# A PSUM bank for each batch of the first scores, chunk by chunk, and two weight statistics moved on VectorE

### What is the reference?

```python
h = jnp.maximum(_layernorm(x, axis=-1), 0.0)            # x: 64 x 128 x 384
for l in range(2):
    m_left = jnp.einsum('bsh,oh->bso', h, W_left[l])
    m_right = jnp.einsum('bsh,oh->bso', h, W_right[l])
    u_left = jnp.einsum('bih,bjh->bij', h, m_left) / temper
    u_right = jnp.einsum('bih,bjh->bij', h, m_right) / temper
    u = u_left * adj_tri + u_left * diag_mask + u_right * jnp.swapaxes(adj_tri, 1, 2)
    delta_exp_u = jnp.exp(u) * adj
    attention = delta_exp_u / (jnp.sum(delta_exp_u, axis=2, keepdims=True) + 1e-10)
    h_lin = jnp.einsum('bsh,oh->bso', h, W_lin[l]) + b_lin[l]
    ctx = jnp.matmul(attention, h_lin)
    h = jax.nn.relu(_layer_norm(ctx, ln_a[l], ln_b[l]))
out = x + h
```

### Which lines change?

The first scores (turn 0) get one PSUM bank per batch, banks 3 to 6, in place of one bank per pair. TensorE goes through them chunk by chunk, all four batches of a chunk before the next chunk. The contexts of turn 0, which use banks 3 to 6 too, wait until the scores of their bank were read. On VectorE, `linear_low(0, 3)` moves behind `score_add(0, 0)`. Of the three `weight_statistics` of turn 1, the two that stood between the statistics of contexts 1 and 2 go to other places: one behind `project(1, 2)`, one behind `linear_sum(1, 0)`.

```diff
+        def score_columns(t, u, b):
+            if t == 0:
+                return bank[:, 3 + b, 0:2 * S]
+            first = units(t)[u][0]
+            return score_bank(t, u)[:, (b - first) * 2 * S:(b - first + 1) * 2 * S]
+
+        def score_sides(t, u):
+            if t == 0:
+                first, end = units(t)[u]
+                return bank[:, 3 + first:3 + end, 0:2 * S].rearrange("p b (m i) -> p b m i", m=2)
+            return score_bank(t, u).rearrange("p (b m i) -> p b m i", m=2, i=128)
...
             def first_scores():
-                for u in range(PAIRS):
-                    pe.wait_ge(linear_full, 3 + u)
-                    for c in range(CH - 1):
-                        pe.wait_ge(project_lo, blocks_done(0, CH + c))
-                        score_part(0, u, 2 * u, c)
-                pe.wait_ge(project_lo, blocks_done(0, BLOCKS - 1))
-                for u in range(PAIRS):
-                    score_part(0, u, 2 * u, CH - 1)
-                for u in range(PAIRS):
-                    for c in range(CH):
-                        mm = score_part(0, u, 2 * u + 1, c)
-                    mm.then_inc(score_mm, 1)
+                for c in range(CH):
+                    pe.wait_ge(project_lo, blocks_done(0, CH + c))
+                    for b in range(GROUP):
+                        if c == 0:
+                            pe.wait_ge(linear_full, b + 1)
+                        mm = score_part(0, b // 2, b, c)
+                        if c == CH - 1 and b % 2:
+                            mm.then_inc(score_mm, 1)
...
                     if b < 2:
-                        pe.wait_ge(linear_full, GROUP * t + (b + 1 if t == 0 else b + 3))
+                        if t == 0:
+                            pe.wait_ge(score_sum, 1)
+                        else:
+                            pe.wait_ge(linear_full, GROUP * t + b + 3)
                     else:
-                        pe.wait_ge(score_sum, PAIRS * t + b - 1)
+                        pe.wait_ge(score_sum, PAIRS if t == 0 else PAIRS * t + b - 1)
...
             linear_low(0, 2)
-            linear_low(0, 3)
             x_moved_low(0)
             x_moved_low(1)
             dve.wait_ge(vec_loaded, VECS)
             score_mask(0, 0)
             x_moved_low(2)
             score_add(0, 0)
+            linear_low(0, 3)
             exponent_mask(0, 0)
...
                 context_stats(t - 1, 0)
                 context_stats(t - 1, 1)
-                if t == 1:
-                    weight_statistics(len(WEIGHTS) - 1, 0, 2)
-                else:
+                if t > 1:
                     project(t, 0)
                 context_stats(t - 1, 2)
                 context_stats(t - 1, 3)
                 context_moments(t - 1, 0, GROUP)
                 if t == 1:
                     project(t, 2)
+                    weight_statistics(len(WEIGHTS) - 1, 0, 1)
                 else:
                     project(t, 1)
                     bias_statistics()
...
                 linear_sum(t, 0)
-                if t > 1:
+                if t == 1:
+                    weight_statistics(len(WEIGHTS) - 1, 1, 2)
+                else:
                     bias_low()
                 linear_low(t, 0)
```

More of the change, by code:

```diff
@@ L508, in score_part @@
             def score_part(t, u, b, c):
-                first = units(t)[u][0]
                 for i, (hs, ns) in enumerate(PASSES):
-                    mm = pe.matmul(score_bank(t, u)[:, (b - first) * 2 * S:(b - first + 1) * 2 * S],
+                    mm = pe.matmul(score_columns(t, u, b),
                                    hT[group_of(t)][hs][:, c, b * S:(b + 1) * S],
@@ L1028, in score_mask @@
                     dve.wait_ge(mask_made, g + 1)
-                side = score_bank(t, u).rearrange("p (b m i) -> p b m i", m=2, i=128)
+                side = score_sides(t, u)
                 dve.copy_predicated(out=side[:, :, 0, :], mask=tri[:, :].bitcast(mybir.dt.uint32).unsqueeze(1)
```

### What does the profiler show before the change?

One profiled execution on the slowest core, in us unless ns is written; L12 is line 12 of the kernel. 1 busy time (PEld: TensorE's weight loads), 2 busy tenths in 40 slices (PEclk: granted clock), 3 DMA queues, 4 the chain that ended last, 5 costly groups with the idle time before them and its releaser, 6 DMA issues.

```text
span 117.7 us, 1891 instructions; the slowest of 8 cores (116.7 to 117.7 us)
## 1 busy us (share of the span) xinstructions
PE 109.9 (93%) x639; PEld 99.5 (85%) x639; DVE 96.2 (82%) x233; ACT 61.8 (53%) x131; POOL 30.6 (26%) x55
## 2 busy tenths in 40 slices
PE   6989999999999999999999999999999999999900
PEld 6968987788988878899988888999999999999600
DVE  0777599998976989978796999966989999688790
ACT  5243649995525625237993253329975232734640
POOL 6054000595000560680000307700021100013170
PEclk9999999999999999999999999999999999999995
DMA  3999996563897640162000002700000030300304
GB/s 93 197 235 264 339 168 140 184 163 74 191 239 176 123 58 1 44 169 54 0 0 6 0 0 68 176 23 0 3 6 0 0 134 2 138 0 0 134 3 134
DMA packets 12089, 11.00 MB, mean 93 GB/s; under 512 B 2064, under 2 KB 11728, under 8 KB 12080
## 3 DMA queue, kind: packets, MB, share of 16 engines
q1 hardware_dynamic: 11088, 9.61, 32.1%
q0 software_dynamic: 704, 1.08, 4.0%
q10 hardware_dynamic: 288, 0.20, 0.5%
HBM read 6.95 MB, written 1.57 MB: 72 GB/s over the span
## 4 chain that ended last, share of the span: by engine, by line
PE 86%; DMA 5%; DVE 3%; SPq 1%; issue 1%; POOL 1%; ACT 0%; DVEq 0%; ACTq 0%
PE bank L387 43%; PE bank L454 17%; PE bank L512 15%; PE bank L582 7%; DMA x_in<-in_x_dram 5%; PE bank L462 2%; PE bank L362 1%; SPq L301 1%; SPq L293 1%; DVE bank L1137 1%; DVE x_bn L929 0%; POOL c_root L1391 0%; DVE bank L1126 0%; DVE z L949 0%; DVE w L922 0%
## 5 line engine op out<-in xcount | busy, mean ns | idle before, releaser
L387 PE MATMUL bank<-hT,w 128*128 128x512 f32 (+1 forms) x270 | 52.5, 350 | 0.0
L387 PEld LDWEIGHTS bank<-hT,w 128*128 128x128 f32 x270 | 43.6, 188 | 6.9 <-DVE w L877 0.3
L721 ACT ACTIVATE nT<-bank 128x512 fp32r<-128x512 f32 (+1 forms) x30 | 15.1, 509 | 16.8 <-PE bank L387 16.8
L454 PE MATMUL bank<-w,hT 128*128 128x384 f32 x117 | 22.1, 337 | 0.0
L454 PEld LDWEIGHTS bank<-w,hT 128*128 128x128 f32 x117 | 20.0, 188 | 0.4 <-ACT hT L669 0.2
L512 PE MATMUL bank<-nT,hT 128*128 128x256 f32 x144 | 19.1, 285 | 0.0
L512 PEld LDWEIGHTS bank<-nT,hT 128*128 128x128 f32 x144 | 18.2, 191 | 0.7 <-DVE nT L993 0.4
L993 DVE TENSOR_TENSOR nT<-bank,nT 128x512 fp32r<-128x512 f32 (+1 forms) x30 | 16.7, 572 | 2.2 <-ACT nT L721 2.2
L727 ACT ACTIVATE h_lin<-lin_full 128x384 fp32r<-128x384 f32 x15 | 7.5, 518 | 10.6 <-DVE lin_full L1001 10.6
L1391 POOL TENSOR_TENSOR c_root<-c_square,half_pow 128x2 f32<-128x2 f32 (+1 forms) x5 | 3.5, 704 | 28.7 <-ACT hT_full L741 28.7
L1386 POOL DMA_DIRECT2D hT_full<-z_blocks x16 | 8.7, 554 | 8.5 <-DVE z_blocks L981 8.5
(11 more groups left out here) (92 smaller groups left out, 128.5 us busy)
## 6 DMA issues: line engine op xcount, KB each, us to landing
x_in<-in_x_dram SPq DMA_DIRECT2D x8, 192.0 KB, 6.9
hT_full<-z_blocks SPq DMA_DIRECT2D x26, 48.0 KB, 2.1
w_raw<-in_L_gnn_W_left_dram SPq DMA_DIRECT2D x2, 576.0 KB, 6.9
w_raw<-in_L_gnn_W_right_dram SPq DMA_DIRECT2D x2, 576.0 KB, 8.6
out_dram<-z SPq DMA_DIRECT2D x3, 384.0 KB, 2.8
hT_full<-z_blocks POOLq DMA_DIRECT2D x22, 48.0 KB, 2.1
w_raw<-_L_gnn_W_lin_turned_dram SPq DMA_DIRECT2D x3, 192.0 KB, 5.3
w_raw<-_L_gnn_W_lin_turned_dram SPq DMA_DIRECT2D x1, 576.0 KB, 11.0
```

The costliest lines, as they stand in the source:

```text
L387: mm = pe.matmul(project_bank(k, first, end), w[ws][:, layer, m, o, c * 128:(c + 1) * 128], hT[g][hs][:, o, first * S:end * S], start=(ope ...
L454: mm = pe.matmul(linear_bank(t, b)[:, 0:H], hT[g][hs][:, c, b * S:(b + 1) * S], w[ws][:, layer, LIN, c, :], start=(i == 0 and not own_bias ...
L721: act.activation(nT[HI][:, c, first:end, m, :], project_bank(k, first, end).rearrange("p (b i) -> p b i", i=S), ACT.Copy).then_inc(project ...
```

### What were the times without the change?

| what | value |
|---|---|
| median of 3 executions | 119.66 us (119.59 to 119.75) |
| the profiled execution | 119.47 us |
| span of its slowest core | 117.7 us |
| spans of all eight cores | 116.7 to 117.7 us |
| TensorE matmul busy | 109.9 us, 93% |
| VectorE busy | 96.2 us, 82% |
| ScalarE busy | 61.8 us, 53% |
| TensorE's share of the chain that ended last | 86% |
| mean granted TensorE clock, slowest core | 0.989 |

### Faster or slower?

About level: a run takes 0.49% less time than it did.

The changed kernel took 119.22 us (median of 9 executions) beside 119.61 us for the kernel before on the same chip. The ratio is 0.9951, with a 95% interval of 0.9927 to 0.9975, so it is 0.59 us faster by the ratio, 0.3 to 0.9 us by its interval. Run again with twelve executions it took 119.22 us beside 119.60 us, ratio 0.9959 (0.9935 to 0.9984), which is 0.49 us.

A forecast was written before the change was run, and what follows sets the result against it. TensorE was taken to bound the kernel where the change acts. Its two terms, 0.26 + 0.43 = 0.69 us, were to reach the end nearly whole: 119.66 - 0.66 = 119.0 us, range 118.75 to 119.5.

The forecast's parts named there:

- second term: First scores of turn 1: 2.58 us against 2.15 us, so 0.43 us of the 0.69 us sum.
- TensorE sets the end, and only its two holes count: Waits run from matmul to matmul, first projections to last turn; only shortening TensorE's row counts, with 0.69 us to gain.
- the statistic moved behind `linear_sum(1, 0)`: VectorE in turn 1: the move delays only work with over a microsecond to spare.
- The first hole: First scores, 36 matmuls: 4.56 us where 4.30 us should do, as chunks ran out before VectorE's low half; 0.26 us closes.
- The second hole: First scores of turn 1: low halves late behind two weight statistics; without these about 0.95 us earlier, closing 0.43 us.
- The statistic put behind project(1, 2) costs almost nothing: VectorE in turn 1: it takes about 0.5 us inside a 0.58 us wait for GpSimd's root.

### Why was the prediction right in direction and range, with its second term nearly twice too large?

It forecast 119.0 us and faster; 119.22 us was measured, with 0.59 us won by the ratio (0.3 to 0.9 us) where 0.66 us was forecast. That interval is too wide to judge the terms; the traces do. Two of the steps below missed: the size of the second term, and which edit makes the gain of the first one last.

**TensorE sets the end, and only its two holes count.** The prediction said that TensorE's own row bounds the kernel, and that TensorE loses time in two places: in the 36 matmuls of the first scores (turn 0) and in the first 18 of the scores of turn 1. Right. With the whole change every piece of the chain outside the two holes kept its length within 0.02 us on all eight cores, and the stretch from the first score to the end fell from 86.78 to 86.30 us on a typical core. The contexts of turn 0, held back by the change, still took 1.06 us for 6 matmuls, and the statistic moved behind `linear_sum(1, 0)` cost TensorE nothing.

**The first hole: 0.26 us, closed because 24 matmuls are ready while VectorE writes the last low half.** The size was right: the 36 matmuls went from 4.55 to 4.31 us. But the prediction counted it as a term that reaches the end by itself, and it does not: with only the banks and the chunk order changed, the 36 scores fell to 4.31 us and the kernel ended no sooner (ratio 0.9986, 0.9961 to 1.0011; the stretch stayed at 86.77 us on seven of eight cores). VectorE's chain had no slack, and TensorE waited 0.14 us in the next projections, for the low half of the second group's input, and 0.09 us more in the scores of turn 1. The gain of the first hole reaches the end only when VectorE's chain comes forward too. The Trainium skill, PSUM — Partial Sum Buffer, The four PSUM rules, says that two accumulations open at once in the same bank and the same 32 partitions cannot both begin with the clearing flag. By that the order over four batches, each begun with `start` as here, needs four banks; no run here tried it with two.

**The second hole: 0.43 us, closed by taking two weight statistics out of VectorE's chain.** The hole closed, but this term of the sum was mis-sized. It was read on core 5 alone; the other seven cores lost 0.20 to 0.25 us there (2.35 to 2.40 us for the 18 scores, against 2.15 us). Core 5 lost some 0.2 us more in the profiled execution. The load of the last weight in the kernel before, on core 0 and then on core 5 (the last number is the us from its issue to its landing):

```profile
w_raw<-_L_gnn_W_lin_turned_dram SPq DMA_DIRECT2D x1, 576.0 KB, 9.8
```

```profile
w_raw<-_L_gnn_W_lin_turned_dram SPq DMA_DIRECT2D x1, 576.0 KB, 11.0
```

On core 5 it was issued at 29.8 us, so it landed at about 40.8 us, and the statistics began at 40.81 us. That is 1.11 us after the contexts' statistics began there (39.70 us), where core 0 needed 0.94 us (39.79 to 40.73 us) and the six others 0.93 or 0.94 us, so 0.17 us later than need be. A sum over the typical core would have been 0.25 + 0.23 = 0.48 us, 119.2 us. For core 5 itself, 0.69 us was nearly what came: 86.98 us there before and 86.30 us after.

**What closes the second hole.** The prediction named the moved statistics, which bring VectorE's last three low halves 0.82 us sooner when they alone are moved (0.95 us were forecast). It had no term for the third edit, `linear_low(0, 3)` (the low half of the last linear product of turn 0) moved behind the sum of the first scores. Each closes it, on the kernel before: the statistics moved alone bring the stretch from 86.78 to 86.55 us, the instruction moved alone to 86.56 us on seven of eight cores. Moved, it fills a wait of 0.54 us for ScalarE's exponent and brings VectorE's chain 0.47 us sooner. With it and the new score order, the statistics can stay where they were, and seven of eight cores still need 86.29 to 86.34 us. No run had the new score order and the moved statistics without the moved `linear_low`. The wait of 0.14 us in the projections stands ahead of the statistics, so moving them cannot take it away, and an estimate from the pieces above is 0.24 - 0.14 + 0.25 = 0.35 us in place of 0.48 us. The Trainium skill, PSUM — Partial Sum Buffer, Engine vs sequencer instructions, says that the queues of ScalarE, VectorE and GpSimd are strictly first in, first out; the traces agree, as one more statistic of 0.45 us put between the contexts' statistics made TensorE's stretch from the first score to the end 0.45 us longer, 87.23 in place of 86.78 us.

**The statistic put behind project(1, 2) costs almost nothing, as it lies in VectorE's wait for GpSimd's root.** Right: on seven cores of the changed kernel the root's consumer starts 0.11 to 0.12 us after the statistic ends, and that is when the root is there (on core 0 at 42.34 + 1.04 = 43.38 us, the consumer at 43.42 us). On core 4 VectorE waits 0.88 us for the root, and its scores take 2.23 us: another weight landed late there, ScalarE waited 0.76 us for it, GpSimd's subtraction began at 40.29 us (39.56 us on core 0), and the root stood behind it.

**Main cause of the measured gain.** TensorE, which sets the end, lost 0.25 us in the first scores and about 0.23 us in the scores of turn 1, waiting for low halves of the projections that VectorE wrote late. The new score order removes the first loss and VectorE's new order removes the second and keeps the first from coming back: 0.48 us less from the first score to the end, where the score order alone gave 0.00 us and the moved `linear_low` alone 0.22 us. On a typical core the moved `linear_low` suffices for VectorE's part.

**What the moved statistics add.** They take the landing of the last weight out of VectorE's chain. With the statistics left in place one core in eight waited 0.23 us for that weight and ended at 86.63 us; with the score order alone one waited 1.19 us and ended at 88.05 us. Of the five kernels whose statistics stood in the chain, four had one such core of eight in their one profiled execution (waits from 0.17 to 1.19 us). In the two kernels with the statistics moved, no core of the sixteen waited for this weight, though one had the late root told of above. As the time is that of the slowest core, this may count for more than the typical core shows. The times do not show it: the ratios with the statistics in place, 0.9974 (0.994 to 1.0008), and moved, 0.9959 (0.9935 to 0.9984), overlap.

### What carries over to other kernels?

When an engine that sets the end is freed of one wait, ask whether the engine that feeds it has slack behind that point. If it has none, as with the score order alone here (0.24 us won, 0.23 us of new waits behind it), the gain is lost again in waits further on; move both. Read a hole's size on all cores, as the page shows the slowest core, whose holes may hang on one late load (0.43 us there, 0.20 to 0.25 us on the others). And judge every edit of a change: the one that looks like tidying, an instruction moved into a wait, can carry about half of it.

### What did the runs show of the hardware that was not expected?

- One 576 KB load of the same weight took 9.8 us to land on one core and 11.0 us on another in one execution. Over the eight cores of the seven executions profiled at the usual pace it took 7.8 to 11.8 us, and where it took 11.8 us VectorE waited 1.19 us for it. All the kernels issue it alike.
- The first profiled execution of the changed kernel took 602.62 us. All eight cores had spans of 600.6 to 600.9 us, and it was TensorE that was slow. Three of the slowest core's groups; behind the bar stand the busy us and the mean ns of one:

```profile
L400 PE MATMUL bank<-hT,w 128*128 128x512 f32 (+1 forms) x270 | 289.9, 1429 | 0.0
L400 PEld LDWEIGHTS bank<-hT,w 128*128 128x128 f32 x270 | 222.0, 924 | 62.0 <-issue 62.0
L1004 DVE TENSOR_TENSOR nT<-bank,nT 128x512 fp32r<-128x512 f32 (+1 forms) x30 | 17.4, 581 | 216.2 <-ACT nT L732 216.2
```

A matmul took 1429 ns where it took 350 ns at the usual pace, and a weight load 924 ns where it took 188 ns, while VectorE's instruction kept its 581 ns (574 ns) and the record gave a granted clock of 1.000. So this slowness does not show in the granted clock. The other 20 executions of the changed kernel took 118.8 to 121.4 us; what slowed this one is not known.
